# A deformable 3x3 convolution on Trainium2: block-diagonal 128x128 products recast as quadruples of 64x64 products

**Profile.** One profiled execution on the slowest core, in us unless ns is written; L12 is line 12 of the kernel. 1 busy time (PEld: TensorE's weight loads), 2 busy tenths in 40 slices (PEclk: granted clock), 3 DMA queues, 4 the chain that ended last, 5 costly groups with the idle time before them and its releaser, 6 DMA issues.

```text
span 502.0 us, 9112 instructions; the slowest of 8 cores (494.0 to 502.0 us)
## 1 busy us (share of the span) xinstructions
PE 449.5 (90%) x3812; PEld 317.8 (63%) x3812; DVE 283.0 (56%) x426; ACT 185.5 (37%) x246; POOL 39.3 (8%) x46
## 2 busy tenths in 40 slices
PE   0659999999999999999998889899678899898995
PEld 0427667785686577864765653475256798687883
DVE  1789765999857674149221136443587836676110
ACT  1072343432532243201000017722769655764100
POOL 3196000000000000500000000000220000000000
PEclk9979999999999999999998999979678879898988
DMA  8602500000000046300000000030010000001001
GB/s 221 225 0 73 191 3 1 1 2 1 3 1 1 2 118 220 101 1 1 1 1 0 3 0 0 6 84 21 15 36 1 1 1 2 20 0 22 0 22 27
DMA packets 12898, 17.96 MB, mean 36 GB/s; under 512 B 9274, under 2 KB 10650, under 8 KB 11832
## 3 DMA queue, kind: packets, MB, share of 16 engines
q1 hardware_dynamic: 12568, 16.17, 10.8%
q10 hardware_dynamic: 288, 1.18, 0.8%
HBM read 14.77 MB, written 1.49 MB: 32 GB/s over the span
## 4 chain that ended last, share of the span: by engine, by line
PE 82%; ACT 6%; DVE 5%; DMA 3%; issue 2%; SPq 0%; POOLq 0%; ACTq 0%; DVEq 0%
PE psum L755 33%; PE psum L872 12%; PE psum L1106 7%; PE psum L1152 7%; PE psum L822 5%; PE psum L885 4%; PE psum L943 3%; PE psum L972 3%; DMA x_raw<-x 3%; PE psum L1064 2%; ACT dist L1434 2%; PE psum L965 2%; PE psum L1128 2%; DVE hat L1805 1%; DVE dist L1795 1%
## 5 line engine op out<-in xcount | busy, mean ns | idle before, releaser
L755 PE MATMUL psum<-terms,u 64*64 64x512 f32 (+2 forms) x1792 | 168.3, 529 | 5.9 <-ACT seam L1274 4.2
L755 PEld LDWEIGHTS psum<-terms,u 64*64 64x64 f32 x1792 | 110.6, 134 | 54.0 <-issue 36.7
L1106 PE MATMUL psum<-hat,win 128*128 128x144 f32 x256 | 49.7, 335 | 5.1 <-DVE hat L1805 3.0
L1106 PEld LDWEIGHTS psum<-hat,win 128*128 128x128 f32 x256 | 43.8, 215 | 12.4 <-issue 11.1
L1434 ACT ACTIVATE dist<-psum 128x1024 f32<-128x1024 f32 x36 | 36.7, 1030 | 22.3 <-PE psum L1064 20.9
L1795 DVE TENSOR_SCALAR dist<-dist 128x1024 f32<-128x1024 f32 x36 | 26.5, 735 | 26.9 <-ACT dist L1434 26.7
L1600 DVE TENSOR_TENSOR terms<-xm 128x1024 f32<-128x1024 f32 x32 | 40.1, 1348 | 2.3 <-ACT xm L1257 2.3
L972 PE MATMUL psum<-zeros 128*128 128x256 f32 x76 | 24.3, 485 | 16.8 <-DMA x_raw<-x 16.8
L1606 DVE TENSOR_TENSOR psum<-mid,psum 128x1024 f32<-128x1024 f32 x16 | 19.7, 1229 | 34.6 <-PE psum L755 34.6
L1152 PE MATMUL psum<-val,wdefs 128*128 128x256 f32 (+3 forms) x120 | 37.9, 448 | 0.0
L1600 DVE TENSOR_TENSOR terms<-sm 128x1024 f32<-128x1024 f32 x32 | 37.2, 1220 | 0.0
(11 more groups left out here) (163 smaller groups left out, 523.4 us busy)
## 6 DMA issues: line engine op xcount, KB each, us to landing
raw<-x SPq DMA_DIRECT2D x4, 1024.0 KB, 12.0
x_raw<-x SPq DMA_DIRECT2D x3, 1024.0 KB, 11.9
w3s<-w SPq DMA_DIRECT2D x1, 2304.0 KB, 10.1
x_raw<-x SPq DMA_DIRECT2D x2, 512.0 KB, 16.1
w4s<-w ACTq DMA_DIRECT2D x1, 864.0 KB, 4.8
out<-outt SPq DMA_DIRECT2D x6, 128.0 KB, 3.0
woffs<-woff SPq DMA_DIRECT2D x1, 576.0 KB, 11.7
sels<-sel SPq DMA_DIRECT2D x1, 576.0 KB
```

Of the source, the lines that this page charges most:

```text
L755: mm = pe.matmul(to[out_part, region, PAIR_W * k:PAIR_W * (k + n_rows)], u4[part, i, v, ky, :], of, start=start, stop=not start, skip_grou ...
L1106: mm = pe.matmul(dst[:, :, :, q:q + PS], win[s % 2][:, strip, i + 1, :], hats_, start=True, stop=True, skip_group_check=True)
```

**Old kernel.**

- runs: 503.65, 503.50, 503.38 us (median 503.5)
- profiled execution, its own time: 503.82 us
- its span on the slowest core (core 4): 502.0 us, so 1.8 us lie around it
- spans of the 8 cores: 494.0 to 502.0 us
- busy: TensorE, VectorE, ScalarE, GpSimd: 90%, 56%, 37%, 8% of the span

**Task.**

```
x = x + L0(group_norm(x))      # a U-shaped stack of 3x3 convolutions, two halvings, two 2x2 deconvolutions
x = x + L1(group_norm(x))      # a deformable 3x3 convolution, 64 channels
```

```
offsets = conv2d(x, w_off, b_off)
val[k]  = bilinear sample of x at (row + ky - 1 + dy[k], col + kx - 1 + dx[k])
out     = sum over k of w_def[:, :, k] @ val[k]
```

**Patch.** Only the deformable layer, the picking of its rows and the layout of their loads change.

- **64x64 products.** Each block-diagonal product becomes four 64x64 products: two halves by two strips. Strip 0 keeps its half (LO to LO, HI to HI); strip 1 changes halves (LO to HI, HI to LO), so that the four products lie in the four quarters of the array. Strips 0 and 1 write to two neighbouring banks. This holds for `distances`, `turn_windows` (now float32 products by the identity instead of transposes), `sample_group` and `weigh`; edge rows have one strip, so two of the four quarters. The weights lose their zero half.
- **Banks in pairs.** Banks (4, 5) and (6, 7) are used in turn by groups, window lots, sums and edges, in the order of `pair_uses`; each use waits until the one before on its pair is taken. A group now holds both strips: six groups for a step, in units 2 to 7, all taken by ScalarE in one copy of 2 x 432 (or 2 x 288) columns. Weighing stands in units 0 to 2.
- **Window lots.** Three lots of six windows, one copy each, no masks; set 1 goes to ScalarE ahead of step 0, all the others to VectorE. In a step they stand in units 6 and 8.
- **Hats by two taps.** `hats` and `product` take two taps at once (four pairs and a single one). `product` of a pair stands behind `hats` of the next.
- **Ahead of step 0.** Set 1 is turned and taken before the first distances; ScalarE takes both parts of the offsets and the excess first. The edge distances come behind the nine taps; the keep-busy products between them go.
- **Own rows.** `own_zeroed` goes; the first picks of each bank start its sum instead.
- **DMAs.** x for the residual is loaded by 34 DMAs instead of 4, each step is stored by 4 instead of 2.

```diff
-GROUPS_AT = {n: [n] if n < STRIP_GROUPS else [2 * n - STRIP_GROUPS, 2 * n - STRIP_GROUPS + 1] for n in range(UNITS)}
-WEIGHED_AT = {1: [0], 2: [1], 3: [2], 4: [3], 5: [4, 5], 6: [6], 7: [7], 8: [8]}
-TURNS = [(0, 4), (4, 8), (8, 12), (12, 16), (16, WINDOWS)]
+GROUPS_AT = {2: [0], 3: [1], 4: [2], 5: [3], 6: [4], 7: [5]}
+WEIGHED_AT = {0: (0, 1, 2), 1: (3, 4, 5), 2: (6, 7, 8)}
+TAP_PAIRS = [(0, 1), (2, 3), (4, 5), (6, 7), (8,)]
+TURNS = [(0, 6), (6, 12), (12, WINDOWS)]
+LOTS_BEFORE, LOTS_AFTER = {6: [0]}, {8: [1, 2]}
+PAIR_BANKS = (4, 6)
...
 def x1_rows():
...
+    for t in range(2):
+        half = HI if h ^ t else LO
+        for below, part in enumerate((LO, HI)):
...
+            for a in range(STEPS):
+                sp.dma_start(to[:, a], of[:, a]).then_inc(x1_in, 16)
...
+def pair_free(*use):
+    before = used_before(*use)
+    if before:
+        pe.wait_ge(*before)
+        settled(pe)
...
 def turn_windows(t, lot):
...
-        mm = pe.transpose(to, rows_in(t)[:, CH * i:CH * i + P], idents[:])
+        for b, part in enumerate((LO, HI)):
+            for h in range(2):
+                o = WIN * (HALF_W * h + PS * i)
+                to = psum[HI if h ^ b else LO, at + b, CH * (i - i0):CH * (i - i0) + CH]
+                mm = pe.matmul(to, rows_in(t)[part, o:o + CH], idents[part, CH * b:CH * b + CH], ...)
...
 def distances(s, n):
...
+    for r0, rows, strip, row in runs:
+        for axis in range(2):
+            for b in range(2):
+                for h, part in enumerate((LO, HI)):
+                    at = BANK // 2 * axis + HALF_W * row
+                    to = psum[HI if h ^ b else LO, 2 * dist_slot(s, n) + b, at:at + HALF_W * rows]
+                    mm = pe.matmul(to, sels[part, 2 * n + axis, :], offs[part, r0:r0 + rows, strip + b, :], ...)
...
 def sample_group(s, g):
...
+    for i in range(g0, g1):
+        for b in range(2):
+            for row, part in enumerate((LO, HI)):
...
+                mm = pe.matmul(dst[:, :, :, q:q + PS], win[s % 2][part, b, i + 1, :], hats_, ...)
...
 # TensorE's step
+    if s > 0:
+        for k in WEIGHED_AT.get(n, ()):
+            weigh(s - 1, k)
+    ... turn_windows of LOTS_BEFORE; sample_group of GROUPS_AT; turn_windows of LOTS_AFTER
...
 # VectorE's step
+    hats(s + 1, 0); step_result(s - 1)
+    hats(s + 1, 1); product(s + 1, 0); hats(s + 1, 2); product(s + 1, 1)
+    take_windows(SET_IN_STEP[s], 0)
+    hats(s + 1, 3); product(s + 1, 2); hats(s + 1, 4); product(s + 1, 3)
+    take_windows(SET_IN_STEP[s], 1); take_windows(SET_IN_STEP[s], 2); product(s + 1, 4)
...
 # ScalarE ahead of step 0
+    take_offsets(0); take_offsets(1); rows_to_turn(1)
+    for n in range(HALVES): take_excess(n)
+    for lot in range(len(TURNS)): take_windows(1, lot)
+    for n in range(UNITS): absolute(0, n)
+    edge_absolute(0)
...
 # TensorE between the deconvolutions
-own_zeroed(0, OWN_BANKS - 1)
-emptied("dec0", 1)
-own_zeroed(OWN_BANKS - 1, OWN_BANKS)
```

More of the change, by code:

```diff
@@ L126, with pair_uses, later_uses @@
 ODD_AT = 32
+LOT, FAR, GROUP, SUM, EDGE, LAST = range(6)
+def pair_uses():
+    uses = [(LOT, n // len(TURNS), n % len(TURNS), 1) for n in range(2 * len(TURNS))]
+    which = 0
+    for use in later_uses():
+        uses.append((*use, which))
+        which = 1 - which
+    return uses
+def later_uses():
+    yield FAR, 0, 0
+    for s in range(STEPS):
+        for n in range(UNITS):
+            if s > 0 and n == 0:
+                yield SUM, s - 1, 0
+            if s < STEPS - 1:
+                for lot in LOTS_BEFORE.get(n, []):
+                    yield LOT, SET_IN_STEP[s], lot
+            for g in GROUPS_AT.get(n, []):
+                yield GROUP, s, g
+            if s < STEPS - 1:
+                for lot in LOTS_AFTER.get(n, []):
+                    yield LOT, SET_IN_STEP[s], lot
+        if s == 0:
+            yield EDGE, 0, 0
+    yield EDGE, 1, 0
+    yield SUM, STEPS - 1, 0
+    yield LAST, 0, 0
 EDGE_REACH = REACH + 1
@@ L156 @@
 SET_OF = {of: t for t, of in enumerate(SETS)}
[L157 to L165, removed]
+SET_IN_STEP = {0: SET_OF[EDGES], 1: SET_OF[2], 2: SET_OF[3]}
+LOTS_BEFORE, LOTS_AFTER = {6: [0]}, {8: [1, 2]}
+ACT_SET = 1
 VAL_PITCH = HALF_W + 2
@@ L297, in build @@
         assert in_v.at <= later.at
[L298 to L302, removed]
+        dist = later("dist", [P, DIST_RING, 2, 2, BANK // 2])
+        win = [later(f"win{j}", [P, 2, WINDOWS, CH]) for j in range(2)]
+        edge_win = later("edge_win", [P, 2, WINDOWS, CH])
+        edge_d = later("edge_d", [P, 2, K * HALF_W])
+        turn_in = later("turn_in", [P, OWN_W * WIN])
         odd_pairs = later("odd_pairs", [P, ODD_PAIRS, OWN_W])
@@ L538, in settled, with pair_at @@
             eng.sem_inc(carried, 1)
-        def group_taken(s, g):
-            return (vals_dve if g % 2 else vals_act), TAKEN_EACH * s + g // 2 + 1
-        def copy_group(s, g, copy):
[L545 to L550, removed]
+        def pair_at(*use):
+            return PAIR_BANKS[next(which for *of, which in USES if tuple(of) == use)]
@@ L888, in deconv, with pick_rows @@
                         mm.then_inc(pe_tiles, 1)
[L890 to L897, removed]
+            def pick_rows(which, first, row, n, begins=()):
                 jobs = []
@@ L1038, in _ @@
                 offset_taps(0, kx)
[L1040 to L1041 removed]
             for kx in range(K):
+                turn_windows(0, kx)
                 offset_taps(1, kx)
[L1044 removed]
+            for lot in range(len(TURNS)):
+                turn_windows(1, lot)
             def distances(s, n):
@@ L1774, in _ @@
             ins.then_inc(edge_step_dve, 1)
-            take_windows(0, 1)
             split_offsets(dve, 0)
-            take_windows(0, 3)
+            for lot in range(len(TURNS)):
+                take_windows(0, lot)
             rows_to_turn(1)
@@ L1831, in step @@
             def step(s):
                 last = s == STEPS - 1
[L1833 to L1846 removed]
+                if not last:
+                    hats(s + 1, 0)
+                else:
+                    edge_product(1)
@@ L1847, in step @@
                 if s + 2 < STEPS:
                     rows_to_turn(SET_OF[s + 2])
-                if not last:
-                    product(s + 1, UNITS - 1)
-            edge_product(0)
-            for n in range(UNITS):
-                hats(0, n)
-                product(0, n)
-                if n == 5:
-                    count_far()
+            for j in range(len(TAP_PAIRS)):
+                hats(0, j)
+                product(0, j)
+                if j == 2:
+                    count_far()
```

462 lines of the change are left out of this document (220 added, 242 removed).

**After the run.** The edit saved 2.5% of the run time.

The changed kernel takes 490.75 us, the median of 4 runs (490.64 to 491.36), against 503.57 for the kernel before on the same chip: a ratio of 0.9748 with a 95% interval of 0.9732 to 0.9763. The forecast was 492.0. Its profiled execution took 491.36 us; its slowest core, core 2, spans 489.5 us against 502.0 before, and the rows of this kernel are of core 2.

A forecast was written before the change was run, and what follows sets the result against it. TensorE was taken as the bound. From the profiled 503.82 us, -3.0 zeroing, +11.7 start, +0.1 step 0, +0.4 steps 1 and 2, -21.8 end, +1.1 stores gave 492.3, median 492.0; own range 487 to 497, whole range 481 to 503.

The forecast's parts named there:

- step 0: First step of the deformable layer, edge rows included: 34 us forecast against 33.9 before, +0.1.
- steps 1 and 2: Middle steps of the deformable layer: 27 us each, 54 together against 53.6 before, +0.4, nothing won.
- start of step 3 to the last sum: Last stretch, with no distances left: six groups, edge, weighing and last row in 13.6 us instead of 35.4, -21.8.
- behind the last sum: Output stores at the end: four in the last step instead of two delay the last row's by an estimated 1.1 us.
- TensorE's work: Per step at 2.4 GHz, four 64x64 records priced at the time of one: 13.2 us instead of 23.9.
- The slower rival: Products not four abreast: sampling quadruple 294 ns, short one 112, +14 us on the forecast, 506; chance 0.16.
- The ring of four taps: In each step, ScalarE's absolutes of taps 4, 6 and 8 wait for VectorE's product pairs: 5 us a step.
- the clock: Waiting TensorE sinks to 1.2 GHz in most steps, slowing its serial piece from last product to first group: 2 us a step.
- Ahead of step 0: From the offsets' end to the first group: first absolute at 364.2, first group at 385.3, 11.7 us later than before.
- SyncE's loads: 34 loads of x at 0.35 to 0.66 us each, 12 to 22 us together, ending before the offsets are stored.
- Joining: VectorE's hats and product of two taps taken together: 2.5 us instead of 2.9.
- its rival: Taking two taps at once saves nothing: holds of 2.9 us, groups of 1.1, about 500 us; chance 0.10.

The follow-up runs named there:

- two quarters: Changed kernel with every crossing of halves taken out, so only two of the four 64x64 quarters work at a time: 513.2 us, ratio 1.017 to the kernel before.
- products early: Changed kernel with VectorE making each tap pair's product directly behind its hats, ahead of the next pair's hats: 479.2 us, ratio 0.951 to the kernel before.
- single taps: Changed kernel with VectorE's hats and products made one tap at a time, each product directly behind its hats: 502.7 us beside 531.1 for the kernel before.

**Why the prediction came out as it did.**

The span of the slowest core went from 502.0 to 489.5; the median of the eight went from 498.2 to 487.4, so 10.9 less and not 12.5. By the rows of before (core 4) and the stretches of after (core 2), term by term:

| term | forecast | measured |
|---|---|---|
| first sampling, with the zeroing | +8.7 | 381.48 - 373.65 = +7.8 |
| step 0 | +0.1 | 32.89 - 33.87 = -1.0 |
| steps 1 and 2 | +0.4 | 53.37 - 53.58 = -0.2 |
| start of step 3 to the last sum | -21.8 | 13.74 - 35.43 = -21.7 |
| behind the last sum | +1.1 | 8.02 - 5.47 = +2.5 |
| sum | -11.5 | -12.5 |

- **TensorE's work**, four abreast at the price of one: right, 145 ns for a sampling quadruple (147), 3.86 us for the weighing (3.9), and shown by the two quarters. The price of a short quadruple was too low: 12 of 64 columns take 0.86 to 0.93 us at full clock, 72 to 77 ns each, priced at 57. The slower rival, that such pairs take turns, is out.
- **The ring of four taps**, 5.0 us a step, and the clock, 2 us a step: the mechanism was right. By the products early a step gives back 4.3 us between sampling and weighing (19.9 to 15.6); the pair of steps 1 and 2 came within 0.6 us of its 54. Costs of a pair: hats 1.23 (1.3), product 1.22 (1.23), a group of 864 columns 0.97 (0.91), a lot 0.95 (0.96).
- **Zeroing**: 3.0 forecast, 2.9 measured.
- **Ahead of step 0**: the first sampling is 0.9 us off, with several misses that cancel in part. A lot of 48 records turned at the lower clock took 1.59 us, priced at 0.69 with the clock up, so the first absolute came at 362.3, where the prediction has 364.2 less 3.0 = 361.2. The clock of 0.50 had been forecast for the waiting TensorE of the steps and was forgotten for the lots. From there to the edge rows it took 15.2 us (to 377.48), forecast 16.0 (364.2 to 378.9 and the flag's 1.3). From the edge rows to the first sampling it took 4.0 us, forecast 5.1: the 1.4 us for a slow first group were put ahead of its first record, and a slow group delays only what follows it.
- **The second half of the offset products** had no term of its own. From the end of the first half to its end it takes 11.6 us on every core of the changed kernel, and 9.5 before. The three window lots between its products turn for longer, and the second of them waits 0.6 us for VectorE, which splits the offsets before it takes the lot ahead. That is 2.1 us against the change.
- **Luck** covered part of that. The products of zeros ahead of the offsets ran partly at the lower clock on the slowest core of both kernels, before the change (first line, core 4, granted clock 0.68) and after it (second line, core 2, 0.78):

```profile
326.27 9.06 PE psum L972 x28
322.81 7.84 PE psum L1014 x28
```

Five cores of either kernel do them at full clock in 6.15 us. The slowest core's gain of 12.5 us holds 1.2 us from this difference, which is in no term of the forecast; why the two values differ is not shown.

- **SyncE's loads**: 0.68 us each, just above the 0.66 of the bracket's end. They ended at 344.6, and the store of the offsets went out at 344.69, 3.1 us behind the end of their splitting at 341.6. No wait of the distances for it shows in the chain, so it stayed hidden.
- **Behind the last sum**: mis-sized. A store of the output took 0.95 us to issue, not 0.64; the last row's two were issued 3.5 us behind their sum. That is 2.5 us of the kernel, with forecast 1.1.
- **Joining** was treated as a saving (2.5 us instead of 2.9 for two taps), and its rival only asked whether it saves. That a coarser grain lengthens the ring's hold, so that single taps win with more work, was in neither.

Nothing of this would have moved the forecast's side: the last stretch gave its 21.7 us, the start lost 7.8 (9.0 without the 1.2 of the zeros' clock), and the steps between stood still because what TensorE gained went into a hold between two other engines.

**What to carry to other kernels.**

When the full engine's work is halved, look for the loop among the others that it had covered: here a ring of four buffers, two engines and an order of issue cost 12 us of what the change could have given, and another order of one engine's instructions gave it back. Joining small operations lowers their sum and raises the distance from first input to first output; where a ring is short, the second counts. And a term ahead of the steady state should be priced with the clock that the waiting there brings about.

**What the runs showed of the hardware.**

- Four 64x64 fp32 products into two banks, two partition halves each, ran in the time of one: 145 ns for 144 columns in runs of four. Two took 149.
- In the two kernels with products of zeros in the waits, the last weighing stands on every core behind a gap of 0.4 to 1.7 us in which TensorE waits for nothing that the profile shows, and takes 5.3 to 6.9 us to the first record of the last row, instead of 4.0 to 4.5. On core 0 of the product early a gap of 0.5 stands ahead of the edge rows, and the weighing is slow too; on core 4 it has neither. What the gap is was not settled.

The busy time around the last full border of the changed kernel (columns as above) shows what TensorE did before and while its clock was low there:

```profile
457.50:460.90 3.40, 0.61 (x17) 0.56 (x20) 3.08 (x4) 0.78 (x2) 0.00 (x0) 0.83 0.00 0
460.90:464.30 3.40, 3.40 (x68) 3.40 (x69) 1.71 (x4) 0.00 (x0) 0.00 (x0) 0.50 0.02 5
464.30:467.70 3.40, 3.40 (x68) 3.38 (x64) 0.00 (x0) 0.00 (x0) 0.00 (x0) 0.67 0.02 5
```

TensorE works for 0.61 us while VectorE is busy, and the weighing behind it runs at 0.50 and 0.67 though TensorE is full again. It is the pattern of the earlier trace rows. Products of zeros in the wait removed it at this place, and the last weighing was then slow.
